# Moving the router's steps to groups 1 to 3 of a steady pass, and two GpSimd products in four instructions each

## The chip, the core and the metric

The kernel runs on one core of one Trainium2 chip. A core has a matrix engine (TensorE, PE in the profile; PEld is its weight load), a vector engine (VectorE, DVE), an activation engine (ScalarE, ACT), GpSimd (POOL) and a queue that issues DMAs (SyncE, SP). Each runs its own instruction stream in order and waits on semaphores. TensorE's results stand in PSUM, in eight banks; all else stands in SBUF. The metric is device time in microseconds (us), lower is better. A time is compared by the median of several runs.

## The reference, cut to what matters

```python
# x: 16 sequences, each 256 channels by 1024
x = x + tanh(g_xattn) * xattn(layernorm(x), ctx)      # channel attention, residual, normalisation over channels
xr = layernorm(x).reshape(-1, 1024)                   # 4096 rows ("tokens" of the second half)
probs = softmax(xr @ wr.T)                            # 8 experts
top, idx = top_k(probs, 2);  gates = top / sum(top)
h = silu(xr @ w1.T);  h = silu(h @ w3.T);  h = h @ w2.T
out = zeros_like(xr)
for k in range(2):
    out = out.at[idx[:, k]].add(gates[:, k:k+1] * h)   # idx is 0..7: only rows 0 to 7 are written
x = x + tanh(g_ffn) * out
```

Since `out` has eight rows that are not zero, the kernel sums gate times h over all 4096 rows before it multiplies by w2, once, at the end. The large matrix products are made of three products of 16-bit halves (high by high, high by low, low by high); a name that ends in `_hi` or `_lo` is such a half.

## The kernel before

**Passes and groups.** The 16 sequences go in eight pairs. A pass j does the second half (FFN) of pair j: sixteen groups of 24 matmuls of 512 columns on 512 rows, eight groups with w1 (0 to 7) and eight with w3 (8 to 15). Between the matmuls of the same pass TensorE does the first half (attention) of pair j+1, cut into fifteen stages; stage s lies in group s+1. Pass 0 also splits w3 into halves and is written apart; passes 1 to 6 are alike (a steady pass); pass 7 has no attention beside it.

**A group on the four engines.** When TensorE has finished a group (`ffn`, lines 585 to 610), ScalarE takes a tanh of the bank (L809), VectorE makes `act_t` of it (L1180), ScalarE writes `h_hi` (L815), VectorE writes `h_lo` (L1185). The banks alternate, so TensorE may start a group once L1180 of two groups before is done. Every engine's order is written out by hand: a loop over groups calls `attention`, then `ffn`, then the rest.

**The attention stages that matter here.** Stage 0 and 2: projections, moved out of PSUM by VectorE (L1132). Stage 1 and 3: softmax on VectorE (L1044 to L1058). While it runs, GpSimd fills the tile `ub` with the product of output bias and mask (L393), in stage 2 and 3 of its own order. Stage 3 and 4: `t_lo` (L1141), which TensorE's L509 waits for. Stage 5 and 6, one for each sequence of the pair: VectorE adds eight bias tiles (L1067), casts `x_hi` (L1033), and GpSimd subtracts `x_lo` = x - `x_hi` (L363). Stage 7 and 8, in groups 8 and 9: TensorE's `long_product` (L529 transposes and L533 products) makes eight tiles in four banks; it needs `x_lo` to begin, and for its fifth tile it needs VectorE to have emptied the first bank. VectorE adds the tiles up (L1082, L1086), takes statistics (L1077) and averages them (L1093); GpSimd makes coefficients from those. GpSimd also adds a bias to the residual (L376, L379) after `x_lo`.

**The router.** `ROUTER` is (6, 7, 8) in a steady pass: TensorE's 64 small matmuls (L617) stand behind group 6, VectorE's `top_two` (L1191 to L1206) behind its work of group 7, ScalarE's exponential (L820) behind its work of group 7, and VectorE's `gates` (L1211 to L1232) ahead of its FFN work of group 8, behind the eight tiles of `long_product`. `ROUTER_FIRST` is the same for pass 0. The gates are first read by `gated_sum` in group 10 (L632).

Of the kernel before, what the change touches and what calls it, by code (L numbers as in the profile page):

```python
# [22 lines left out]
ALU = mybir.AluOpType  # L23
# [9 lines left out]
P = 128  # L33
NB = 16
S = 256
T = 1024
TC = 512
# [3 lines left out]
TT = T // P  # L41
# [17 lines left out]


ROUTER_FIRST = (7, 8, 9)
ROUTER = (6, 7, 8)


H1S = 2.0 ** -16
# [4 lines left out]
def build(nc, a, out):  # L70
    ctx = ExitStack()

    def sb(name, shape, dt=F32):
        return ctx.enter_context(nc.sbuf_tensor(name, shape, dt))

    def sem(name):
        return ctx.enter_context(nc.semaphore(name))
# [13 lines left out]
    def first_pair(j):  # L91

        return isinstance(j, int) and j == 0
# [5 lines left out]
    with ctx:  # L99
# [15 lines left out]
        xs = [xbuf[:, 1, b] for b in range(2)]  # L115
        w2st = xbuf[:, :, :, :, :].rearrange("p a b c t -> p (a b c) t")
        x_hi = sb("x_hi", [P, 2, CH, T], F16)
        x_lo = sb("x_lo", [P, 2, CH, T], F16)
# [7 lines left out]
        u = [ub[:, b, :].rearrange("p (t n) -> p t n", t=TT) for b in range(2)]  # L126
# [12 lines left out]
        bo_b = sb("bo_b", [P, S])  # L139
# [13 lines left out]
        m1c = mcur[:, 0:16].rearrange("p (b t) -> p b t", b=2)  # L153
# [64 lines left out]
        sm = {n: sem(n) for n in names}  # L218
# [93 lines left out]
        def _(pool):  # L312
# [34 lines left out]
            def largest(n, k):  # L347

                pool.wait_ge(sm["w_max"], n + 1)
                pool.partition_all_reduce(sc[:, k, 1:2], sc[:, k, 0:1], P, RMAX).then_inc(sm["w_all"], 1)  # L350

            def y_largest(j, n):

                pool.wait_ge(sm["y_max"], 2 * j + 2)
                pool.tensor_tensor(pspare[:, :], minus[:, 0:1], minus[:, 0:1], ALU.mult)
                pool.partition_all_reduce(ms[:, 1, 0:n], ms[:, 0, 0:n], P, RMAX).then_inc(sm["y_all"], 1)

            def ln1(q):
                coefs(q, mv, co, CH, EPS, XS, "ln1", (sm["xs_ready"], q))

            def x_low(q, b):
                pool.wait_ge(sm["xhi_ready"], q + 1)
                pool.tensor_tensor(x_lo[:, b], xs[b], x_hi[:, b], ALU.subtract).then_inc(sm["xlo_ready"], 1)  # L363

            def add_beta(q, b, c):

                for n in (2 * c, 2 * c + 1):
                    h = slice(TC * (n % 2), TC * (n % 2) + TC)
                    if n == 0:
                        pool.wait_ge(sm["mrow_in"], 16 * (q + 1))  # L370
                        pool.wait_ge(sm["xs_ready"], q + 1)
                        pool.wait_ge(sm["gcol_set"], 1)
                        need(pool, sm["xpre_ready"], q)
                    else:
                        pool.wait_ge(sm["mtmp_step"], 7 * q + 2 * n)
                    pool.tensor_tensor(mtmp[:, :], mrow[:, h], gcol[:, 1, c:c + 1].broadcast_to([P, TC]), ALU.mult)\  # L376
                        .then_inc(sm["mtmp_step"], 1)
                    pool.wait_ge(sm["mtmp_step"], 7 * q + 2 * n + 1)
                    pool.tensor_tensor(xa[b][:, c, h], xa[b][:, c, h], mtmp[:, :], ALU.add)\  # L379
                        .then_inc(sm["mtmp_step" if n < 3 else "xpre_ready"], 1)  # L380

            def attention(j, s, jn=None):
                if s == 1 and first_pair(j):
                    largest(1, 0)
                if s == 12 and jn is not None:
                    y_largest(jn, 2)
                if s in (3, 4) and not first_pair(j):
                    ln1(2 * j + s - 3)
                if s in (2, 3):

                    b = s - 2
                    pool.wait_ge(sm["sm_copy"], 2 * j + b + 1)
                    pool.tensor_tensor(u[b], bo_b[:, :].unsqueeze(1).broadcast_to([P, TT, S]),  # L393
                                       m1c[:, b, :].unsqueeze(2).broadcast_to([P, TT, S]), ALU.mult)\
                        .then_inc(sm["ub_part"], 1)
                if s in (5, 6):
                    x_low(2 * j + s - 5, s - 5)
                if s in (1, 2) and first_pair(j):
                    add_beta(s - 1, s - 1, 0)
                    add_beta(s - 1, s - 1, 1)  # L400
                if s in (7, 8):
                    b, q = s - 7, 2 * j + s - 7
                    if s == 7 and not first_pair(j):
                        add_beta(q, b, 0)
                    coefs(q, mvc, coc, TT, EPS * XS * XS, 1.0, "cn", (sm["v_ready"], TT * q), m1c[:, b, :])
                    if s == 8 and not first_pair(j):
                        add_beta(q, b, 0)
                    if not first_pair(j):
                        add_beta(q, b, 1)
                if s in (10, 11):  # L410
                    b, q = s - 10, 2 * j + s - 10
                    coefs(q, mv2, co2, CH, EPS, XS, "ln2", (sm["xs2_ready"], q))
# [6 lines left out]
            for s in range(STAGES):  # L419
                attention(0, s, 1)  # L420
# [9 lines left out]
        def _(pe):  # L430
# [216 lines left out]
            def group(j, g, ja=None, w3=False):  # L647

                for d in range(FT):
# [5 lines left out]
                    ffn(j, g, d)  # L655
                if g == (ROUTER_FIRST if w3 else ROUTER)[0]:
                    if w3:
# [47 lines left out]
        def _(act):  # L705
# [93 lines left out]
            def attention_late(j, s, jn=None):  # L799

                if s in (13, 14) and jn is not None:
                    y_high(jn, s - 13)
                if s in (4, 5) and not first_pair(j):
                    normed(2 * j + s - 4, s - 4, co, sm["ln1_coef"], sm["xs_ready"])
# [13 lines left out]
            def gates(j):  # L818
                act.wait_ge(sm["rt_gap"], j + 1)
                act.activation(gd[:, 1, :], gd[:, 0, :], ACT.Exp, scale=fs[:, 2:3]).then_inc(sm["rt_exp"], 1)  # L820

            def group(j, g, ja=None, w3=False, jn=None):
# [11 lines left out]
                if ja is not None:  # L834
                    attention_late(ja, g - 1, jn)
                if g == (ROUTER_FIRST if w3 else ROUTER)[1]:
                    gates(j)
# [45 lines left out]
        def _(dve):  # L883
# [111 lines left out]
            def weight(i):  # L995

                (hi, lo), n, k = ((w1_hi, w1_lo), (w3_hi, w3_lo))[i // 16], i % 16, i // 16
                at = slice(512 * (n % 2), 512 * (n % 2) + 512)
                bk = wbk[i % 4] if i < 16 else wbk[2 + i % 2]
                dve.wait_ge(sm["w_hi"], i + 1)  # L1000
                dve.scalar_tensor_tensor(out=lo[:, n // 2, at], in0=bk[:, :], scalar=sc[:, k, 2:3],
                                         in1=hi[:, n // 2, at], op0=ALU.mult, op1=ALU.subtract)\
                    .then_inc(sm["w_lo"], 1)
# [231 lines left out]
            def group(j, g, ja=None, w3=False, jn=None):  # L1235
# [5 lines left out]
                if w3:  # L1241
                    for i in w3_banks(g, middle=True):
                        weight(i)
                if g == (ROUTER_FIRST if w3 else ROUTER)[2]:
                    gates(j)
# [5 lines left out]
                if jn is not None:  # L1251
                    y_next(jn, g - 1)
                if g == (ROUTER_FIRST if w3 else ROUTER)[1]:
                    top_two(j)
# [82 lines left out]
```

## Time and profile before

| | |
|---|---|
| median of 3 runs | 1243.17 us (1241.69 to 1245.37) |
| the profiled execution | 1245.78 us, of which span 1244.0 us |
| TensorE busy | 1102.8 us (89%) |
| VectorE busy | 842.8 us (68%) |
| ScalarE, GpSimd busy | 466.9 us (38%), 387.2 us (31%) |
| DMA | 52 GB/s of HBM over the span |
| chain that ended last | TensorE 42%, VectorE 34%, ScalarE 10%, GpSimd 3% |

The page gives busy time by engine, the span in 40 slices, and the chain of work that ended last: followed back from the end, at each step, to what released it. No engine holds most of that chain, so the share of busy time doesn't say what a change is worth; it is read stage by stage. The views used below are the list of waits (who waited for whom), the timeline of one engine (start in us from the span's start, duration in us, instruction, and in brackets the idle time before it with what ended it), and busy time by window.

### The profile page before, as it was taken

The numbers are of one execution on the slowest core, as the hardware profiler recorded it, in microseconds if no ns is written. First come the engines' busy times: TensorE is split into PE (matmuls) and PEld (weight loads), VectorE is DVE, ScalarE is ACT, GpSimd is POOL, SyncE is SP. The second block draws the span as 40 slices with busy tenths as digits, with TensorE's granted clock in tenths as the row PEclk, the third lists the DMA queues.
The fourth block names the chain that finished last, engine by engine and source line by source line (L and its number), as shares of the span: only waits on it lengthen the run. The fifth ranks groups of instructions, "written<-read, shape, count | busy, mean of one in ns | idle before, by whom it ended". The sixth has DMA issues, their size and how long they took to land.

```text
span 1244.0 us, 18398 instructions
## 1 busy us (share of the span) xinstructions
PE 1102.8 (89%) x6871; PEld 646.5 (52%) x6871; DVE 842.8 (68%) x1951; ACT 466.9 (38%) x762; POOL 387.2 (31%) x404
## 2 busy tenths in 40 slices
PE   1656699899989999899989999899989999799998
PEld 1445455655556546554556546554556546555553
DVE  4589567975696758865696757875696757864322
ACT  3662434234234524244234524244234524234231
POOL 2281012550255113550255113550255113540000
PEclk9977699999999999899999999899999999899999
DMA  9601300041001500041001500041001500023000
GB/s 271 169 18 73 114 1 1 2 142 62 1 1 35 170 2 1 1 150 55 1 1 34 170 2 1 1 148 57 1 1 34 170 2 1 1 86 138 1 1 1
DMA packets 35214, 65.78 MB, mean 53 GB/s; under 512 B 1758, under 2 KB 19748, under 8 KB 35132
## 3 DMA queue, kind: packets, MB, share of 16 engines
q1 hardware_dynamic: 33660, 63.25, 15.8%
q8 instruction: 66, 1.08, 0.4%
q10 hardware_dynamic: 1472, 1.31, 0.4%
q14 instruction: 16, 0.13, 0.0%
HBM read 47.75 MB, written 16.81 MB: 52 GB/s over the span
## 4 chain that ended last, share of the span: by engine, by line
PE 42%; DVE 34%; ACT 10%; issue 9%; POOL 3%; DMA 1%; ACTq 0%; DVEq 0%; POOLq 0%
PE bank L608 26%; PE bank L479 6%; DVE ub L1067 5%; DVE act_t L1180 3%; DVE ub L1086 3%; ACT h_hi L815 3%; DVE xbuf L1109 3%; DVE h_lo L1185 3%; DVE ub L1082 2%; ACT ub L786 2%; DVE xt_lo L1161 2%; PE bank L533 2%; PE bank L488 2%; DVE bst L1103 2%; DVE bst L1022 2%
## 5 line engine op out<-in xcount | busy, mean ns | idle before, releaser
L608 PE MATMUL bank<-xt_hi,w1b 128*128 128x512 f16 x1024 | 328.2, 381 | 20.4 <-DVE xt_lo L1161 14.1
L608 PE MATMUL bank<-w3b,h_hi 128*128 128x512 f16 x1024 | 310.3, 385 | 2.8 <-DVE act_t L1180 2.8
L608 PE MATMUL bank<-w3b,h_lo 128*128 128x512 f16 x512 | 196.2, 383 | 0.0
L608 PE MATMUL bank<-xt_lo,w1b 128*128 128x512 f16 x512 | 195.1, 381 | 0.0
L1185 DVE SCALAR_TENSOR_TENSOR h_lo<-act_t,h_hi 128x512 f16<-128x512 f32 x128 | 125.7, 982 | 91.5 <-ACT h_hi L815 91.5
L1180 DVE SCALAR_TENSOR_TENSOR act_t<-act_t,bank 128x512 f32<-128x512 f32 x128 | 85.9, 671 | 133.5 <-ACT act_t L809 133.2
L809 ACT ACTIVATE act_t<-bank,fs 128x512 f32<-128x512 f32 x128 | 87.4, 683 | 234.4 <-PE bank L608 234.4
L608 PEld LDWEIGHTS bank<-xt_hi,w1b 128*128 128x128 f16 x1024 | 100.4, 98 | 135.0 <-DVE xt_lo L1161 13.6
L815 ACT ACTIVATE h_hi<-act_t 128x512 f16<-128x512 f32 x128 | 80.6, 630 | 219.7 <-DVE act_t L1180 219.7
L608 PEld LDWEIGHTS bank<-w3b,h_hi 128*128 128x128 f16 x1024 | 100.6, 99 | 73.8 <-DVE act_t L1180 4.2
L393 POOL TENSOR_TENSOR ub<-bo_b,mcur 128x2048 f32<-128x2048 f32 x16 | 57.6, 3600 | 202.2 <-DVE dg L1044 202.2
L529 PE MATMUL bank<-ident,xbuf 128*128 128x128 f32 x256 | 55.1, 301 | 51.9 <-DVE ub L1086 43.6
L479 PE MATMUL bank<-wqk_hi,x_hi 128*128 128x512 f16 x256 | 87.7, 388 | 7.6 <-DVE x_hi L907 7.6
L1132 DVE SCALAR_TENSOR_TENSOR ub<-bank,ysc,qkb_b 128x512 f32<-128x512 f32 x64 | 47.3, 749 | 63.7 <-PE bank L479 63.7
L379 POOL TENSOR_TENSOR xbuf<-xbuf,mtmp 128x512 f32<-128x512 f32 x64 | 84.6, 1321 | 5.0
L333 POOL TENSOR_TENSOR co<-mv,minus 128x2 f32<-128x2 f32 x32 | 7.2, 224 | 253.0 <-DVE mv L1028 143.6
L608 PEld LDWEIGHTS bank<-w3b,h_lo 128*128 128x128 f16 x512 | 50.8, 99 | 62.6 <-issue 3.9
L709 ACT ACTIVATE xbuf<-xbuf,co 128x1024 f32<-128x1024 f32 x64 | 75.7, 1231 | 19.1 <-POOL co L345 19.1
L529 PEld LDWEIGHTS bank<-ident,xbuf 128*128 128x128 f32 x256 | 37.1, 154 | 82.5 <-DVE ub L1086 52.3
L608 PEld LDWEIGHTS bank<-xt_lo,w1b 128*128 128x128 f16 x512 | 50.2, 98 | 53.9 <-issue 0.8
L363 POOL TENSOR_TENSOR x_lo<-xbuf,x_hi 128x2048 f16<-128x2048 f32 x16 | 65.5, 4096 | 39.3 <-DVE x_hi L1033 39.3
L786 ACT ACTIVATE ub<-ub,coc 128x256 f32<-128x256 f32 x128 | 64.7, 588 | 33.9 <-POOL coc L345 33.8
(189 smaller groups left out, 1946.6 us busy)
## 6 DMA issues: line engine op xcount, KB each, us to landing
xbuf<-in_x_dram SPq DMA_DIRECT2D x16, 1024.0 KB, 5.8
out_dram<-xbuf SPq DMA_DIRECT2D x16, 1024.0 KB, 4.7
x_lo<-in_ctx_dram SPq DMA_DIRECT2D x16, 512.0 KB, 5.9
mrow<-in_mask_dram SPq DMA_DIRECT2D x16, 512.0 KB, 4.5
w1b<-in_w_dram SPq DMA_DIRECT2D x8, 512.0 KB, 7.5
w3b<-in_w_dram SPq DMA_DIRECT2D x8, 512.0 KB, 7.4
xbuf<-in_w_dram SPq DMA_DIRECT2D x1, 4096.0 KB, 13.6
ub<-in_wq_dram ACTq DMA_DIRECT2D x1, 256.0 KB
```

The source lines that it names most:

```text
L363: pool.tensor_tensor(x_lo[:, b], xs[b], x_hi[:, b], ALU.subtract).then_inc(sm["xlo_ready"], 1)
L379: pool.tensor_tensor(xa[b][:, c, h], xa[b][:, c, h], mtmp[:, :], ALU.add)\
L479: mm = pe.matmul(att[t][:, :], left[b][:, c, P * t:P * t + P], right[:, c, :], start=n == 0, stop=n == 5)
L529: pe.transpose(bk[:, P * c:P * c + P], xs[b][:, c, P * t:P * t + P], ident[:, :])
L608: mm = pe.matmul(bk[:, :], left, right, start=d == 0 and n == 0, stop=d == FT - 1 and n == 2)
L709: ins = act.activation(xs[b][:, c, :], xa[b][:, c, :], ACT.Identity, bias=c_[:, 3, c:c + 1], scale=c_[:, 2, c:c + 1])
L786: act.activation(u[b][:, t, :], u[b][:, t, :], ACT.Identity, bias=coc[:, 3, t:t + 1], scale=coc[:, 2, t:t + 1]).then_inc(sm["v_ready"], 1)
L809: act.activation(act_t[:, g % 2, :], fbk[g % 2][:, :], ACT.Tanh, scale=fs[:, 0:1] if first else fs[:, 1:2]).then_inc(sm["th_ready"], 1)
L815: act.activation(h1_hi[:, g, :] if first else h2_hi[:, g % 3, :], act_t[:, g % 2, :], ACT.Copy, scale=H1S if first else H2S).then_inc(sm[" ...
L1067: ins = dve.scalar_tensor_tensor(out=u[b][:, t, :], in0=cb[:, b, :], scalar=m2c[:, b, t:t + 1], in1=u[b][:, t, :], op0=ALU.mult, op1=ALU.add)
L1180: dve.scalar_tensor_tensor(out=buf, in0=buf, scalar=1.0, in1=fbk[g % 2][:, :], op0=ALU.add, op1=ALU.mult)\
L1185: dve.scalar_tensor_tensor(out=lo, in0=buf, scalar=H1S if first else H2S, in1=hi, op0=ALU.mult, op1=ALU.subtract).then_inc(sm["h_lo"], 1)
```

## The change

`ROUTER` becomes (1, 2, 3) for the steady passes and the last one. So TensorE's 64 small matmuls stand behind group 1, `top_two` and the exponential behind the work of group 2, and `gates` behind the attention work of group 3. Pass 0 keeps its places. GpSimd's `x_lo` subtraction and its product of bias and mask, until now one instruction of 2048 columns each, are four instructions of 512 columns; the semaphore is raised by the fourth.

```diff
-ROUTER = (6, 7, 8)
+ROUTER = (1, 2, 3)
...
             def x_low(q, b):
                 pool.wait_ge(sm["xhi_ready"], q + 1)
-                pool.tensor_tensor(x_lo[:, b], xs[b], x_hi[:, b], ALU.subtract).then_inc(sm["xlo_ready"], 1)
+                for h in range(4):
+                    n, at = h // 2, slice(TC * (h % 2), TC * (h % 2) + TC)
+                    ins = pool.tensor_tensor(x_lo[:, b, n, at], xs[b][:, n, at], x_hi[:, b, n, at], ALU.subtract)
+                ins.then_inc(sm["xlo_ready"], 1)
...
                     pool.wait_ge(sm["sm_copy"], 2 * j + b + 1)
-                    pool.tensor_tensor(u[b], bo_b[:, :].unsqueeze(1).broadcast_to([P, TT, S]),
-                                       m1c[:, b, :].unsqueeze(2).broadcast_to([P, TT, S]), ALU.mult)\
-                        .then_inc(sm["ub_part"], 1)
+                    for h in range(4):
+                        tt = slice(2 * h, 2 * h + 2)
+                        ins = pool.tensor_tensor(u[b][:, tt, :], bo_b[:, :].unsqueeze(1).broadcast_to([P, 2, S]),
+                                                 m1c[:, b, tt].unsqueeze(2).broadcast_to([P, 2, S]), ALU.mult)
+                    ins.then_inc(sm["ub_part"], 1)
```

In the changed file a line behind these edits has a number that is 3 to 5 higher.

VectorE in a steady pass, from its last work of group 7 to its first of group 8, before:

```order
L1180 SCALAR_TENSOR_TENSOR act_t<-act_t,bank 128x512
L1185 SCALAR_TENSOR_TENSOR h_lo<-act_t,h_hi 128x512
L1191 COPY lg<-bank 128x64
L1194 TENSOR_TENSOR lgs<-lg 128x32
L886 MEMSET spare 128x1
L1198 MAX top<-lgs 128x8 x4
L1201 TENSOR_TENSOR gd<-top 128x4
L1203 MAX_INDEX topi<-top,lgs 128x8 x4
L1206 CAST topf<-topi 128x8
L1081 ISA
L1082 TENSOR_TENSOR ub<-ub,bank 128x256
L1086 SCALAR_TENSOR_TENSOR ub<-bank,mcur,ub 128x256
```

The same place in the changed kernel:

```order
L1185 SCALAR_TENSOR_TENSOR act_t<-act_t,bank 128x512
L1190 SCALAR_TENSOR_TENSOR h_lo<-act_t,h_hi 128x512
L1086 ISA
L1087 TENSOR_TENSOR ub<-ub,bank 128x256
L1091 SCALAR_TENSOR_TENSOR ub<-bank,mcur,ub 128x256
```

The seven lines of `top_two` are gone from between `h_lo` of group 7 and the first tile of `long_product`. They stand in group 2 now, ahead of the projections that group 3 moves out of PSUM:

```order
L1190 SCALAR_TENSOR_TENSOR h_lo<-act_t,h_hi 128x512
L1196 COPY lg<-bank 128x64
L1199 TENSOR_TENSOR lgs<-lg 128x32
L891 MEMSET spare 128x1
L1203 MAX top<-lgs 128x8 x4
L1206 TENSOR_TENSOR gd<-top 128x4
L1208 MAX_INDEX topi<-top,lgs 128x8 x4
L1211 CAST topf<-topi 128x8
L1136 ISA
L1137 SCALAR_TENSOR_TENSOR ub<-bank,ysc,qkb_b 128x512
```

`gates` moved in the same way, from behind the tiles of group 8 to behind the four L1137 of group 3. On GpSimd, in pass 0 and in the steady passes, where the coefficients of the second normalisation are followed by both sequences' `x_lo` and the residual's bias, before and then in the changed kernel:

```order
L338 TENSOR_TENSOR co<-co,nhalf 128x2
L345 TENSOR_TENSOR co<-co 128x2
L363 TENSOR_TENSOR x_lo<-xbuf,x_hi 128x2048 x2
L370 REGISTER_ALU
L376 TENSOR_TENSOR mtmp<-mrow,gcol 128x512
```

```order
L338 TENSOR_TENSOR co<-co,nhalf 128x2
L345 TENSOR_TENSOR co<-co 128x2
L365 TENSOR_TENSOR x_lo<-xbuf,x_hi 128x512 x8
L373 REGISTER_ALU
L379 TENSOR_TENSOR mtmp<-mrow,gcol 128x512
```

Two instructions became eight at that place; nothing else moved on GpSimd.

## Rows read from the trace of the kernel before

**Rows 1.** List of waits, TensorE: total us, times, longest us.
```profile
PE bank L529 <- DVE ub L1086: 43.6, 10, 5.9
```

**Rows 2.** Windows of a steady pass: from:to, length, then busy us (instructions) by engine.
```profile
589.30:621.00 31.70, 31.70 (x180) 18.23 (x179) 20.98 (x48) 10.03 (x19) 7.48 (x6) 1.00 0.00 1
...
654.60:695.40 40.80, 40.71 (x272) 25.25 (x270) 30.63 (x88) 16.18 (x27) 21.58 (x26) 1.00 0.27 79
...
711.10:719.30 8.20, 5.61 (x34) 2.67 (x34) 5.50 (x7) 3.19 (x6) 0.00 (x0) 1.00 0.01 2
```

**Rows 3.** Timeline of TensorE, groups 6 to 8 of a steady pass.
```profile
629.81 0.17 PE L617 MATMUL bank<-wr_t,xt_hi 128*128 128x16 f16 x1
...
631.42 0.38 PE L608 MATMUL bank<-xt_hi,w1b 128*128 128x512 f16 x1
...
636.60 0.38 PE L529 MATMUL bank<-ident,xbuf 128*128 128x128 f32 x2
...
648.72 0.69 PE L529 MATMUL bank<-ident,xbuf 128*128 128x128 f32 x2 [5.87 <-DVE ub L1086]
...
654.60 0.38 PE L529 MATMUL bank<-ident,xbuf 128*128 128x128 f32 x2
```

**Rows 4.** Timeline of VectorE, groups 6 to 9 of the same pass.
```profile
632.43 3.01 DVE L1185 SCALAR_TENSOR_TENSOR h_lo<-act_t,h_hi 128x512 f16<-128x512 f32 x1 [0.69 <-ACT h_hi L815]
...
641.04 3.40 DVE L1185 SCALAR_TENSOR_TENSOR h_lo<-act_t,h_hi 128x512 f16<-128x512 f32 x1 [0.70 <-ACT h_hi L815]
...
647.74 0.41 DVE L1082 TENSOR_TENSOR ub<-ub,bank 128x256 f32<-128x256 f32 x1
...
658.84 0.18 DVE L1093 BATCH_NORM_AGGREGATE mvc<-bst 128x2 f32<-128x6 f32 x1
...
659.40 0.14 DVE L1211 TENSOR_SCALAR gd<-gd 128x4 f32<-128x4 f32 x1
...
661.00 0.69 DVE L1180 SCALAR_TENSOR_TENSOR act_t<-act_t,bank 128x512 f32<-128x512 f32 x1
...
662.99 0.41 DVE L1082 TENSOR_TENSOR ub<-ub,bank 128x256 f32<-128x256 f32 x1
...
671.76 0.18 DVE L1093 BATCH_NORM_AGGREGATE mvc<-bst 128x2 f32<-128x6 f32 x1
```

**Rows 5.** Timeline of GpSimd, the same stretch.
```profile
630.81 4.08 POOL L363 TENSOR_TENSOR x_lo<-xbuf,x_hi 128x2048 f16<-128x2048 f32 x1
639.82 4.07 POOL L363 TENSOR_TENSOR x_lo<-xbuf,x_hi 128x2048 f16<-128x2048 f32 x1 [4.93 <-DVE x_hi L1033]
```

**Rows 6.** Two lines of GpSimd, all instructions: duration ns min/median/max.
```profile
L376 POOL TENSOR_TENSOR mtmp<-mrow,gcol x64: 1031/1040/1532, 55.2 to 1103.5; 128x512 f32<-128x512 f32 x64
L393 POOL TENSOR_TENSOR ub<-bo_b,mcur x16: 3596/3602/3604, 65.0 to 1039.1; 128x2048 f32<-128x2048 f32 x16
```

**Rows 7.** Timelines of GpSimd and VectorE, first attention, ahead of pass 0.
```profile
86.48 4.25 POOL L363 TENSOR_TENSOR x_lo<-xbuf,x_hi 128x2048 f16<-128x2048 f32 x1
...
82.52 4.28 DVE L1067 SCALAR_TENSOR_TENSOR ub<-cb,mcur,ub 128x256 f32<-128x256 f32 x1
...
86.72 4.29 DVE L1067 SCALAR_TENSOR_TENSOR ub<-cb,mcur,ub 128x256 f32<-128x256 f32 x1
```

**Rows 8.** Timeline of VectorE and of TensorE, groups 3 to 5 of the steady pass.
```profile
613.42 0.69 DVE L1141 SCALAR_TENSOR_TENSOR t_lo<-bank,t_hi 128x512 f16<-128x512 f32 x1
...
614.66 0.27 PE L509 MATMUL bank<-t_hi,wv_hi 128*128 128x256 f16 x1
```

**Rows 9.** Timeline of TensorE, end of the steady pass.
```profile
696.48 0.60 PE L608 MATMUL bank<-w3b,h_hi 128*128 128x512 f16 x2 [0.47 <-DVE act_t L1180]
...
712.30 0.39 PE L608 MATMUL bank<-xt_hi,w1b 128*128 128x512 f16 x1 [1.18 <-DVE xt_lo L1161]
```

**Rows 10.** Timeline of TensorE, group 8 of pass 0.
```profile
230.24 0.44 PE L529 MATMUL bank<-ident,xbuf 128*128 128x128 f32 x2 [4.09 <-DVE ub L1086]
...
235.01 0.38 PE L529 MATMUL bank<-ident,xbuf 128*128 128x128 f32 x2
```

## The prediction

> **What bounds the kernel now.** I read the list of waits first, since no engine holds most of the chain. The one large wait of TensorE is for VectorE's L1086, the first adding-up of `long_product`: 43.6 us in ten waits, the longest 5.9 [rows 1]. Then I cut a steady pass into windows. From 589.3 to 621.0 TensorE is busy 31.70 of 31.70 us, and from 654.6 to 695.4 it is busy 40.71 of 40.80 [rows 2]: there the matmuls are the bound, and an engine beside them has room. What lies between is read engine by engine. TensorE does the router from 629.81 to 631.42, reaches `long_product` at 636.60, does four tiles, then stands for 5.87 us until 648.72, and the next two tiles take until 654.60 [rows 3]. That last number is a second loss: the four tiles ahead of the idle took 648.72 - 5.87 - 636.60 = 6.25 us, 1.56 each; the two behind it took 5.88, 2.94 each, at the lower of the two clock levels. On VectorE there are two long `h_lo`, 3.01 and 3.40 us, where the same instruction takes 0.69 elsewhere; `top_two` fills the time up to 647.74, and `gates` that from 659.40 to 661.00 [rows 4]. The long ones stand inside GpSimd's `x_lo` instructions and end 0.55 us after these [rows 4, 5]: 632.43 + 3.01 = 635.44 against 630.81 + 4.08 = 634.89, and 641.04 + 3.40 = 644.44 against 639.82 + 4.07 = 643.89. So VectorE, when both inputs lie in SBUF, waits until GpSimd's instruction is over. From about 621 us to the end of the pass the chain is VectorE's, with GpSimd and ScalarE between its steps, but TensorE is close behind.
>
> **The router's matmuls.** They cost 631.42 - 629.81 = 1.61 us [rows 3], and go from a place that was followed by TensorE's idle time into one where TensorE is the bound [rows 2]. So all that follows group 1 is later by 1.61 us, up to group 7, whose end stays where it was. VectorE's chain that begins at 621 takes the 1.61 in full: **+1.61**.
>
> **What a piece costs.** GpSimd's product of 512 columns takes 1040 ns and that of 2048 takes 3602 [rows 6]: 1.67 ns a column and 0.19 us an instruction. An `x_lo` of 4.07 us in four pieces is then 4 x ((4.07 - 0.19) / 4 + 0.19) = 4.64 us, 1.16 a piece.
>
> **First x_lo of a pass (place A).** VectorE asks 1.62 us after GpSimd starts, so it now waits for the second piece alone. But behind that `h_lo` VectorE has eight bias tiles whose inputs lie in SBUF too. The first attention shows what happens then: with two `x_lo` behind each other one bias tile gets in between, and the next one waits the whole second `x_lo`, 4.28 and 4.29 us [rows 7]. The engines take turns. So VectorE still waits for all that is left of GpSimd's work, which is now 0.56 us more: I take **+0.5**, between 0.56 lost and 2.46 gained (4.08 - 1.62) if VectorE were let through all its instructions first. `x_lo` is ready at 630.81 + 1.61 + 4.64 + 0.85 for VectorE's two turns = 637.9, and TensorE, at 636.60 as before, waits 1.3 us for it. That is hidden as long as the fifth tile waits longer.
>
> **Second x_lo (place B).** VectorE asks 641.04 - 639.82 = 1.22 us after the start, just behind the end of the first piece at 1.16. It waits for the second, to 2.32, and is done 0.55 later: 2.32 + 0.55 - 1.22 = 1.65 us instead of 3.40 [rows 4, 5]. What follows is tiles with one input in PSUM, which nothing holds up. **-1.75**, between nothing and -2.71 (all of 3.40 - 0.69), which it reaches if it slips in behind the first piece.
>
> **top_two and gates.** `top_two` leaves 644.44 to 647.74, **-3.30**; `gates` leaves 659.40 to 661.00, **-1.60** [rows 4]. In groups 2 and 3 they lie beside a TensorE that is busy throughout [rows 2]. What could be late there is `t_lo`, done at 613.42 + 0.69 = 614.11 for a matmul at 614.66 [rows 8], 0.55 us of cover. If all of `gates` lay ahead of it, TensorE would wait 1.60 - 0.55 = 1.05 us a pass; I take nothing, as VectorE waits for the projections there and `top_two` is over before the later of these, and keep 6 x 1.05 = 6.3 us for the range. ScalarE's exponential now waits for `top_two` in group 2; behind it are the projections' scalings, which wait for VectorE in any case. No DMA moves.
>
> **The wait and the clock.** The fifth tile can start at 648.72 + 1.61 + 0.5 - 1.75 - 3.30 = 645.78. The fourth ends at 637.9 + 6.25 = 644.15, so TensorE stands 1.3 and then 1.6 us instead of 5.87. At the end of the pass it stands 8.20 - 5.61 = 2.59 us within 8.2 us and keeps the full clock, 1.00 [rows 2]; so I take the full clock. TensorE's tiles then cost 5.88 - 2 x 1.56 = 2.76 us less. VectorE, which needed 658.84 - 647.74 = 11.10 us for the eight tiles of the first sequence, needs what it needs for the second, 671.76 - 662.99 = 8.77 [rows 4]: **-2.33**.
>
> **The sum.** VectorE's chain: 1.61 + 0.5 - 1.75 - 3.30 - 2.33 - 1.60 = **-6.87 us a pass**. TensorE: 648.72 - 645.78 = 2.94, and 2.76, is 5.70 us earlier at the sixth tile's end. Behind that it is full to 695.4 [rows 2], but it then waits for VectorE 0.47 and 1.18 us [rows 9], and these waits give the missing 1.17. GpSimd's coefficients and ScalarE's normalisation hang on VectorE and move with it. Six steady passes: -41.2. Pass 0 has the pieces alone: A and B give -1.25, and its own idle of 4.09 us with 235.01 - 230.24 - 2 x 1.56 = 1.65 us of low clock behind it [rows 10] may go too, so between -1.25 and -2.9; I take -2.0. In the first attention eight pieces take turns with eight tiles: between -1.3 and +2.2 (four tiles of 0.56 more), I take +0.6. Pass 7 has TensorE alone: nothing. Together -42.6. The profiled execution took 1245.78 us (span 1244.0), so 1203.2; the median of the runs lies 2.6 below it: **1200.6 us**.
>
> **Rivals.** *The clock falls all the same*, on the two short idles: for it, pass 0 lost it after 4.09 us [rows 10]; against it, the end of the pass [rows 2]. Then the 2.33 is not gained: 4.54 x 6 + 1.25 - 0.6 = 27.9, 1215 us.
>
> *GpSimd does not let go between pieces.* Then B gives nothing, A and B lose 0.56 each, TensorE stands some 4.9 us and the clock term shrinks to about 0.5: 1.61 + 1.12 - 3.30 - 0.5 - 1.60 = -2.7 a pass, with 1.7 lost elsewhere -14, 1229 us. For it: the pieces have no wait between them, as the two `x_lo` of rows 7 had. Against it: those two ran without a gap and a tile still got in [rows 7]. The Trainium skill, "GPSIMD Engine Reference", section "2.1 Instruction dispatch", says that a GpSimd core begins its share of the next instruction as soon as its share of this one is done, with no barrier in between, which would speak for this rival. By that rule the sum is this rival's; no row here has two long GpSimd instructions without any wait between them.
>
> *Slower: a piece costs more than a quarter.* Place: both `x_lo` of a pass. VectorE waits for about four pieces at A and two at B, so each us more in a piece costs it 6 us a pass, and the gain of 6.87 is gone at 1.16 + 6.87 / 6 = 2.3 us a piece; at 2.4 us a steady pass loses 0.6 and pass 0 some 5, 1252 us with the first attention. For it: `x_lo` mixes three operands in two widths, and no piece of it has been seen. Against it: 1040 ns for 512 columns, 64 times [rows 6].
>
> *The change doesn't do what it says*: the order of instructions shows that it does. What could remain is that TensorE, which is close to being the bound of the second half too, takes the gain back somewhere; that is in "no difference" below.
>
> **How the numbers follow.** The forecast 62%, with its own range 1190 (B slips in at the first piece, A free) to 1207 (`t_lo` late). The clock 18%, 1208 to 1215. GpSimd keeping the port 13%. Slower 4%, no difference 3%. The range 1188 to 1218 holds the first two, 8 in 10. A measurement of this kernel can tell 0.3% (3.7 us) from no change: faster 0.93, same 0.03, slower 0.04.
>
> **What would show it.** Right: `h_lo` of group 7 at about 1.65 us and that of group 6 near 0.7 + 0.7 with the bias tiles behind it stretched to over 1 us; no wait of 5.9 us for L1086 but one of 1 to 2, and one of about 1 for `x_lo`; clock 1.00 through group 8; a steady pass some 7 us shorter. Wrong: `h_lo` still at 3 us or more (GpSimd keeps the port); clock near 0.5 behind a short wait; a wait of TensorE at L509 or for L1132 in groups 3 to 5 (the moved steps are not hidden); `x_lo` pieces over 1.3 us.

## The result, and the profile after

The changed kernel takes **1200.16 us** (median, 1198.79 to 1201.14) where the kernel before, run beside it, takes 1243.58 (1241.69 to 1245.37): a ratio of 0.965, 95% interval 0.9633 to 0.9668. The profiled execution took 1200.52 us, its span is 1198.7. Of the 45.3 us that the span lost against 1244.0, the six steady passes together hold 41.2, pass 0 holds 3.1 and the stretch ahead of it, with the first attention, 0.9.

List of waits, TensorE, of the changed kernel (total us, times, longest), the lines that answer to [rows 1]:

```profile
PE bank L534 <- DVE ub L1091: 14.1, 8, 5.9
...
PE bank L534 <- POOL x_lo L365: 7.4, 8, 1.7
```

The 5.9 is left over from the first attention, ahead of pass 0. In a steady pass the wait of 5.87 [rows 3] has become two short ones. Timeline of TensorE in the third steady pass, the first tile of `long_product`, then the fifth:

```profile
620.52 0.44 PE L534 MATMUL bank<-ident,xbuf 128*128 128x128 f32 x2 [0.84 <-POOL x_lo L365]
...
628.07 0.44 PE L534 MATMUL bank<-ident,xbuf 128*128 128x128 f32 x2 [1.24 <-DVE ub L1091]
```

Timeline of VectorE in that pass, answering to [rows 4]: groups 6 and 7, the first `long_product` tile, the averages behind the eighth, and group 8.

```profile
613.84 1.22 DVE L1038 CAST x_hi<-xbuf 128x2048 f16<-128x2048 f32 x1
...
616.95 1.20 DVE L1190 SCALAR_TENSOR_TENSOR h_lo<-act_t,h_hi 128x512 f16<-128x512 f32 x1 [0.70 <-ACT h_hi L820]
618.08 1.38 DVE L1072 SCALAR_TENSOR_TENSOR ub<-cb,mcur,ub 128x256 f32<-128x256 f32 x1
619.38 1.37 DVE L1072 SCALAR_TENSOR_TENSOR ub<-cb,mcur,ub 128x256 f32<-128x256 f32 x1
620.67 0.47 DVE L1072 SCALAR_TENSOR_TENSOR ub<-cb,mcur,ub 128x256 f32<-128x256 f32 x1
...
623.05 1.21 DVE L1038 CAST x_hi<-xbuf 128x2048 f16<-128x2048 f32 x1
624.18 0.67 DVE L1185 SCALAR_TENSOR_TENSOR act_t<-act_t,bank 128x512 f32<-128x512 f32 x1
625.55 1.61 DVE L1190 SCALAR_TENSOR_TENSOR h_lo<-act_t,h_hi 128x512 f16<-128x512 f32 x1 [0.69 <-ACT h_hi L820]
627.08 0.41 DVE L1087 TENSOR_TENSOR ub<-ub,bank 128x256 f32<-128x256 f32 x1
...
635.85 0.18 DVE L1098 BATCH_NORM_AGGREGATE mvc<-bst 128x2 f32<-128x6 f32 x1
...
636.40 0.66 DVE L1185 SCALAR_TENSOR_TENSOR act_t<-act_t,bank 128x512 f32<-128x512 f32 x1
```

Timeline of GpSimd beside it, answering to [rows 5]: the four pieces of the first `x_lo`.

```profile
615.33 1.16 POOL L365 TENSOR_TENSOR x_lo<-xbuf,x_hi 128x512 f16<-128x512 f32 x1
616.45 1.16 POOL L365 TENSOR_TENSOR x_lo<-xbuf,x_hi 128x512 f16<-128x512 f32 x1
617.57 1.60 POOL L365 TENSOR_TENSOR x_lo<-xbuf,x_hi 128x512 f16<-128x512 f32 x1
619.14 1.33 POOL L365 TENSOR_TENSOR x_lo<-xbuf,x_hi 128x512 f16<-128x512 f32 x1
```

The two engines take turns where both inputs of VectorE's instruction lie in SBUF. `h_lo` asks inside the second piece, waits for its end at 616.45 + 1.16 = 617.61 and is done 0.54 later; the third piece is held up meanwhile (1.60). The next two bias tiles wait for one piece each, 1.38 and 1.37 instead of 0.47, and hold up the fourth piece in their turn (1.33). What `h_lo` gains, 3.01 - 1.20 = 1.81, the two bias tiles give back: 0.91 + 0.90 = 1.81.

So where did the third steady pass lose its 6.59 us (the six lost between 6.6 and 7.3, 6.87 on average)? Windows of the third steady pass of before and then of the changed kernel (from:to, length, busy us and instructions of PE, PEld, DVE, ACT, POOL, then the granted clock), and of before the two casts and the `act_t` that mark its stages:

```profile
572.32:712.30 139.98, 130.79 (x829) 76.52 (x829) 100.72 (x234) 51.36 (x83) 48.55 (x48) 0.98 0.15 46
```

```profile
554.74:688.13 133.39, 128.09 (x829) 75.05 (x829) 96.14 (x234) 51.38 (x83) 50.41 (x60) 1.00 0.14 48
```

```profile
629.32 1.22 DVE L1033 CAST x_hi<-xbuf 128x2048 f16<-128x2048 f32 x1
...
638.53 1.21 DVE L1033 CAST x_hi<-xbuf 128x2048 f16<-128x2048 f32 x1
639.67 0.67 DVE L1180 SCALAR_TENSOR_TENSOR act_t<-act_t,bank 128x512 f32<-128x512 f32 x1
```

| stage of the pass, VectorE's starts | before | after | difference | forecast |
|---|---|---|---|---|
| start to first `x_hi` | 57.00 | 59.10 | +2.10 | +1.61 |
| first to second `x_hi` (place A) | 9.21 | 9.21 | 0.00 | +0.5 |
| second `x_hi` to `act_t` of group 7 | 1.14 | 1.13 | 0 | 0 |
| that to the first tile (place B, `top_two`) | 8.07 | 2.90 | -5.17 | -5.05 |
| first tile to the averages (wait and clock) | 11.10 | 8.77 | -2.33 | -2.33 |
| averages to `act_t` of group 8 (`gates`) | 2.16 | 0.55 | -1.61 | -1.60 |
| that to the next pass | 51.30 | 51.73 | +0.43 | 0 |
| sum | 139.98 | 133.39 | -6.59 | -6.87 |

### The profile page after: what moved, and what is told of

Its sections match the earlier page's. It is cut to its first block, busy times and chain, and to the rows that moved or that the text cites. A ratio compares the mean times of both kernels' runs of the same rounds, so it can differ in the third digit from the quotient of the medians.

```text
span 1198.7 us, 18494 instructions
## 1 busy us (share of the span) xinstructions
PE 1086.2 (91%) x6871; PEld 640.0 (53%) x6871; DVE 809.0 (67%) x1951; ACT 467.3 (39%) x762; POOL 402.8 (34%) x500
## 4 chain that ended last, share of the span: by engine, by line
PE 52%; DVE 28%; ACT 9%; issue 7%; POOL 2%; DMA 1%; ACTq 0%; POOLq 0%; DVEq 0%
PE bank L613 31%; PE bank L484 6%; DVE ub L1072 5%; PE bank L538 4%; PE bank L493 3%; DVE act_t L1185 2%; DVE xbuf L1114 2%; ACT h_hi L820 2%; DVE xt_lo L1166 2%; ACT ub L791 2%; DVE bst L1108 2%; DVE bst L1027 2%; DVE ub L1091 1%; PE bank L534 1%; DVE x_hi L1038 1%
## 5 line engine op out<-in xcount | busy, mean ns | idle before, releaser
L613 PE MATMUL bank<-w3b,h_hi 128*128 128x512 f16 x1024 | 305.0, 380 | 1.4 <-DVE act_t L1185 1.4
L1190 DVE SCALAR_TENSOR_TENSOR h_lo<-act_t,h_hi 128x512 f16<-128x512 f32 x128 | 99.7, 779 | 91.5 <-ACT h_hi L820 91.5
L398 POOL TENSOR_TENSOR ub<-bo_b,mcur 128x512 f32<-128x512 f32 x64 | 64.6, 1039 | 210.5 <-DVE dg L1049 210.5
L365 POOL TENSOR_TENSOR x_lo<-xbuf,x_hi 128x512 f16<-128x512 f32 x64 | 80.0, 1281 | 36.0 <-DVE x_hi L1038 31.8
L1137 DVE SCALAR_TENSOR_TENSOR ub<-bank,ysc,qkb_b 128x512 f32<-128x512 f32 x64 | 47.1, 749 | 59.9 <-PE bank L484 59.9
L534 PE MATMUL bank<-ident,xbuf 128*128 128x128 f32 x256 | 51.2, 282 | 22.8 <-DVE ub L1091 14.1
L538 PE MATMUL bank<-m_lo,x_hi 128*128 128x256 f16 x256 | 70.8, 277 | 0.0
```

Source lines behind the costliest of these rows:

```text
L365: ins = pool.tensor_tensor(x_lo[:, b, n, at], xs[b][:, n, at], x_hi[:, b, n, at], ALU.subtract)
L398: ins = pool.tensor_tensor(u[b][:, tt, :], bo_b[:, :].unsqueeze(1).broadcast_to([P, 2, S]), m1c[:, b, tt].unsqueeze(2).broadcast_to([P, 2, ...
L538: mm = pe.matmul(bk[:, S:2 * S], left[:, b, c, P * t:P * t + P], right[:, b, c, :], start=n == 0, stop=n == 5)
L613: mm = pe.matmul(bk[:, :], left, right, start=d == 0 and n == 0, stop=d == FT - 1 and n == 2)
L1190: dve.scalar_tensor_tensor(out=lo, in0=buf, scalar=H1S if first else H2S, in1=hi, op0=ALU.mult, op1=ALU.subtract).then_inc(sm["h_lo"], 1)
```

## The experiments

Medians are of four runs each; the kernel before, run beside them in three sets, took 1243.0, 1242.8 and 1242.3 us (the changed kernel's row is the comparison above). The pass is the third steady one; "eight tiles" is the stretch from the first tile of `long_product` to the averages in that pass, with the mean granted clock in it where it was read.

| kernel | median us | ratio to before, 95% | pass | eight tiles |
|---|---|---|---|---|
| before | 1243.0 | 1 | 139.98 | 11.10, 0.70 |
| router alone | 1222.63 | 0.9819 to 0.9852 | 136.46 | 9.90, 0.83 |
| split alone | 1223.37 | 0.9819 to 0.9852 | 136.83 | 9.65, 0.82 |
| changed | 1200.16 | 0.9633 to 0.9668 | 133.39 | 8.77, 1.00 |
| first x_lo whole | 1201.55 | 0.9651 to 0.9683 | 133.10, once 135.11 | 8.76, 1.00 |
| bias product whole | 1199.80 | 0.9633 to 0.9665 | 133.56 | 8.77 |
| gates back | 1203.33 | 0.9653 to 0.9701 | 134.55 | 8.77 |
| second x_lo in 8 | 1191.53 | 0.9563 to 0.9612 | 132.67 | 8.77 |
| router alone, matmuls in the idle | 1213.07 | 0.9734 to 0.9786 | 135.39 | 8.77, 1.00 |
| both x_lo in 8 | 1196.65 | 0.9607 to 0.9655 | 133.20 | 8.96 |
| first whole, second in 8 | 1191.42 | 0.9566 to 0.9612 | 132.48 | 8.77 |

### The two parts alone

The kernel before with the router's line alone:

```diff
-ROUTER = (6, 7, 8)
+ROUTER = (1, 2, 3)
```

> The router's steps in groups 1, 2, 3; GpSimd's x_lo and bias product whole, as before. By the terms of the prediction a steady pass gives up 3.30 (top_two) and 1.60 (gates) and takes 1.61 for the matmuls, -3.29 us; TensorE's fifth tile of group 8 then comes at 647.03 and the fourth ends at 642.85, so it still stands 4.2 us, and pass 0 of before kept 1.65 us of low clock behind an idle of 4.09: the clock term is between 0 and -1.1. Six passes: -20 to -26 us, so 1217 to 1224 us. A rival, that the moved steps were mostly slowed by GpSimd and the split alone would have freed them, expects under 10 us of gain, over 1233. A second rival, that the clock follows from the router's stall and not from the length of the idle, expects the clock at full and -5.6 a pass, 1210.

The changed kernel with that line put back:

```diff
-ROUTER = (1, 2, 3)
+ROUTER = (6, 7, 8)
```

> The two GpSimd products in four instructions each; the router in groups 6, 7, 8, as before. By the terms of the prediction +0.5 (first x_lo) and -1.75 (second) make -1.25 us in each of seven passes; TensorE's idle in group 8 is still 4.6 us, so the clock falls as before. With -0.9 us of the first attention, about -10: 1234 us. Pass 0 of the changed kernel, which has the split alone, became 3.1 us shorter; a rival that takes this for every pass expects -22, 1221 us. If the two parts of the change only pay together (each alone leaves the idle long enough for the clock to fall), this run and the one with the router alone give clearly less in sum than the 43.4 us of the whole change.

Measured: 20.4 us less for the router alone, at the low end of the first theory's range, and 19.7 us less for the split alone, near the rival's number and not mine. The two sum to 40 of the 43.4 us, so the parts hardly need each other. Timeline of TensorE at the fifth tile, and windows over the eight tiles, first of the router alone and then of the split alone:

```profile
638.42 0.69 PE L529 MATMUL bank<-ident,xbuf 128*128 128x128 f32 x2 [4.09 <-DVE ub L1086]
```

```profile
637.44:647.34 9.90, 8.92 (x54) 6.35 (x55) 8.94 (x25) 0.69 (x1) 4.55 (x4) 0.83 0.01 2
```

```profile
635.74 0.48 PE L534 MATMUL bank<-ident,xbuf 128*128 128x128 f32 x1 [3.83 <-DVE ub L1091]
```

```profile
634.76:644.41 9.65, 8.67 (x54) 6.24 (x55) 8.84 (x26) 0.69 (x1) 3.63 (x4) 0.82 0.01 2
```

The idle is as forecast for the router (4.2) and shorter than forecast for the split (4.6). The clock still falls, but in this pass for less long: of the 2.33 us, 1.20 are gone with an idle of 4.09 and 1.45 with 3.83. So the clock term is not all or nothing. Nor does the length of the idle alone set it: in the fourth steady pass of the split alone TensorE waits 3.83 as well, and the clock is as low as in the kernel before. Window over that pass's eight tiles:

```profile
771.71:782.83 11.12, 10.14 (x54) 6.92 (x55) 8.94 (x26) 0.69 (x1) 3.63 (x4) 0.70 0.01 1
```

In the six passes together the eight tiles gain 7.0 us with the router alone and 5.5 with the split alone. These 5.5 are about half of the 10.6 us by which I misjudged the split; place A's +0.5, which did not come in any of seven passes, is the next. In the split alone the third pass is 3.15 us shorter: 1.45 from this, 1.79 from the second `h_lo` (1.61 for 3.40), 0.24 from a shorter `top_two`, less 0.34 ahead of the first `x_hi` (TensorE's wait behind group 0, 1.42 for 1.08). In the router alone it is 3.52 shorter, where -3.38 (`top_two`), -1.60 and -1.20 would be 6.2: the matmuls and what stands ahead of the first `x_hi` take 1.83, and TensorE, now later than VectorE in the second sequence's tiles, gives back 0.84 behind group 8.

### Is it the clock? Matmuls in the idle time

The router alone, and in each steady pass sixteen matmuls more between the fourth tile and the wait for the fifth; their result is not read.

```diff
+                    if ja is not None and not w3 and (g, d) == (FT, 4):
+                        for _ in range(16):
+                            pe.matmul(rbk[:, :], h1_hi[:, 0, 0:P], w3_hi[:, 0, 0:512], start=True, stop=True)
                     if ja is not None:
                         attention(ja, g - 1, d)
```

> The router alone moved, as in the run of that name (1222.6 us), and sixteen matmuls of 512 columns more in TensorE's idle time of 4.1 us ahead of the fifth long_product tile in the steady passes; their result goes to the router's bank and is never read. If the low clock (3.41 us in each steady pass of that run) is what makes its eight tiles 9.90 us instead of 8.77, the clock now stays at full and a pass is about 1.1 us shorter: 1222.6 - 6.8 = 1216 us, between 1214 and 1218. A rival (the tiles take longer because TensorE starts the fifth late and VectorE then finds only one tile ready at a time, at any clock): no gain, 1222 to 1225, with the clock at full.

Timeline of TensorE there, and the window over the eight tiles:

```profile
630.68 3.62 PE L655 MATMUL bank<-w3b,h_hi 128*128 128x512 f16 x16
634.94 0.44 PE L529 MATMUL bank<-ident,xbuf 128*128 128x128 f32 x2 [0.65 <-DVE ub L1089]
```

```profile
633.96:642.73 8.77, 8.12 (x59) 5.84 (x58) 8.66 (x26) 0.69 (x1) 4.55 (x4) 1.00 0.00 0
```

More work for TensorE, and a faster kernel: 1213.07 for 1222.63, slightly below the 1214 to 1218 expected. The fifth tile waits for the same instruction of VectorE, the clock stays at 1.00, and the tiles take 8.77 instead of 9.90, 1.13 less, as the theory says. The pass is 1.07 shorter, the six steady passes together 7.6. The two profiled spans differ by 9.3: pass 0 takes 1.2 back, and 2.9 lie ahead of it, where the code is the same (pass 0 starts at 144.3 here and at 147.2 there). The rival falls.

### Who waits for whom at the first x_lo

```diff
-                for h in range(4):
+                if b == 0:
+                    ins = pool.tensor_tensor(x_lo[:, b], xs[b], x_hi[:, b], ALU.subtract)
+                for h in range(4 * b):
```

> The changed kernel, with x_lo of the pair's first sequence whole again. The prediction's term for that place is +0.5 us a pass for VectorE (it waits for all of GpSimd's work, in pieces or not, and pieces are more of it); h_lo of group 6 should be 3 us again and the bias tiles behind it 0.47 each, with the second sequence's x_hi cast at the same place within 0.5 us. TensorE's wait of 0.84 us for x_lo goes; its wait for L1091 grows by as much, since VectorE's chain sets the fifth tile. So between 0 and -4 us against the changed kernel: 1196 to 1200. A rival (x_lo is what TensorE stands for, so each of the 0.84 us counts): -5 us or more, 1195. A second (the early pieces let h_lo by and that is worth the 1.8 us that h_lo gained): +6 to +12 us, 1206 to 1212.

Timeline of VectorE, group 6 to the second cast:

```profile
617.25 3.00 DVE L1192 SCALAR_TENSOR_TENSOR h_lo<-act_t,h_hi 128x512 f16<-128x512 f32 x1 [0.70 <-ACT h_hi L822]
620.18 3.24 DVE L1074 SCALAR_TENSOR_TENSOR ub<-cb,mcur,ub 128x256 f32<-128x256 f32 x8
623.35 1.21 DVE L1040 CAST x_hi<-xbuf 128x2048 f16<-128x2048 f32 x1
```

The casts stand 9.20 us apart, as in the changed kernel and in before (9.21): at this place the pieces neither cost VectorE anything nor give it anything. TensorE's wait for `x_lo` is gone, and that for the fifth tile grew from 1.24 to 2.29. The time is 1201.55 against 1200.16 with overlapping intervals: no difference, slightly above the 1196 to 1200 that I expected. The profile has a reason for the upper side: in the second of the six steady passes the clock fell behind the 2.29 us. Timeline of TensorE and window of that pass, and the window of the next, where the same wait was followed by full clock:

```profile
493.59 0.44 PE L536 MATMUL bank<-ident,xbuf 128*128 128x128 f32 x2 [2.29 <-DVE ub L1093]
```

```profile
493.59:502.05 8.46, 8.46 (x50) 5.96 (x51) 7.42 (x21) 0.44 (x1) 5.80 (x6) 0.80 0.01 2
628.36:635.80 7.44, 7.44 (x54) 5.58 (x55) 7.41 (x22) 0.69 (x1) 5.81 (x6) 1.00 0.01 2
```

That pass is 135.11 us long, the next 133.10.

### The bias product whole

```diff
-                    for h in range(4):
-                        tt = slice(2 * h, 2 * h + 2)
...
+                    pool.tensor_tensor(u[b], bo_b[:, :].unsqueeze(1).broadcast_to([P, TT, S]),
```

> The changed kernel, with the product of bias and mask whole again. In a steady pass it runs beside the softmax, in groups 2 to 4, where TensorE is busy throughout: the scores' subtraction goes from 0.58 back to 1.85 us twice, the eight products behind it from 0.41 to 0.22, 1.0 us more on VectorE, and nothing of it on the path: each steady pass within 0.1 us. In the first attention, where TensorE waits for VectorE, the eight products are 0.48 instead of 1.11 us each on average less, so the start of pass 0 can only move by -3.3 to +0.6 us. So 1197 to 1201 us. A rival (the split of this product is part of the gain): 1 us in each of seven passes, 1207 us.

1199.80 us, no difference: this edit of the change does nothing that can be measured. The run shows the turns at their plainest, in the first attention, where eight pieces of `x_lo` meet eight bias tiles. Timelines of VectorE and of GpSimd:

```profile
82.89 1.37 DVE L1070 SCALAR_TENSOR_TENSOR ub<-cb,mcur,ub 128x256 f32<-128x256 f32 x1
...
84.18 1.38 DVE L1070 SCALAR_TENSOR_TENSOR ub<-cb,mcur,ub 128x256 f32<-128x256 f32 x1
```

```profile
82.65 1.33 POOL L365 TENSOR_TENSOR x_lo<-xbuf,x_hi 128x512 f16<-128x512 f32 x1
...
83.94 1.34 POOL L365 TENSOR_TENSOR x_lo<-xbuf,x_hi 128x512 f16<-128x512 f32 x1
```

One piece, one tile, 1.29 us a round, where pieces alone follow at 616.45 - 615.33 = 1.12. There is no wait between the pieces, and VectorE gets in all the same.

### gates back in group 8

```diff
-ROUTER = (1, 2, 3)
+ROUTER = (1, 2, 8)
```

> The changed kernel with gates back in group 8 (ROUTER is 1, 2, 8); top_two stays in group 2. The prediction's term for gates is -1.60 us a pass, as VectorE's chain from the first long_product tile to the end of the pass is the bound: six passes 9.6 us longer, 1209.5 us, with act_t of group 8 1.6 us behind the last L1098 where it follows now at once, the clock at full as before and the eight tiles still 8.8 us. A rival (TensorE is close to the bound there, so gates were mostly hidden): under 0.5 us a pass, 1200 to 1203.

`act_t` of group 8 stands 2.15 us behind the first average, for 0.55, so VectorE pays the 1.60. The pass is 134.55 long, 1.16 more, and the six together are 7.5 longer. TensorE, nearly the bound in the second sequence's tiles, hides 0.4 of the 1.60 in five of the six passes, and 0.25 come back ahead of the first `x_hi` (explained under "Router's matmuls" below); TensorE's wait behind group 0, which differs from pass to pass, was 0.22 longer in this one. So the term was right for VectorE and too large by 0.65 for the pass. The medians differ by 3.2 only: the profiled run starts pass 0 at 142.2, 3.6 us ahead of the changed kernel's 145.8, in code that is the same in both. By the passes the forecast (9.6) is nearer than the rival (under 3), by the median the rival is: 1203.33 lies at its upper end.

### More pieces

The second `x_lo` in eight instructions of 256 columns, the bias product whole:

```diff
-                for h in range(4):
-                    n, at = h // 2, slice(TC * (h % 2), TC * (h % 2) + TC)
+                step = TC // 2 if b == 1 else TC
+                for h in range(CH * T // step):
+                    n, at = step * h // T, slice(step * h % T, step * h % T + step)
```

> The changed kernel with the bias product whole and with x_lo of the second sequence in eight instructions of 256 columns (the first's stays in four). At 0.19 us an instruction and 1.67 ns a column a piece is 0.62 us; h_lo of group 7 asks 1.2 us after the first begins, just behind the end of the second, waits for the third, and is 1.86 + 0.55 - 1.22 = 1.2 us long instead of 1.61, or 0.7 if it slips in at the second's end. Since VectorE's chain sets the fifth tile, TensorE's idle of 1.24 us shrinks by as much, 0.4 to 0.9 us in seven passes: 3 to 6 us, 1194 to 1197. A rival (GpSimd's longer x_lo delays what is behind it, the residual's bias, and through that VectorE): no gain, 1200 or more.

Timeline of VectorE, `h_lo` of group 7, and of GpSimd, pieces one to three:

```profile
618.63 0.69 DVE L1189 SCALAR_TENSOR_TENSOR h_lo<-act_t,h_hi 128x512 f16<-128x512 f32 x1 [0.70 <-ACT h_hi L819]
```

```profile
617.42 0.67 POOL L366 TENSOR_TENSOR x_lo<-xbuf,x_hi 128x256 f16<-128x256 f32 x1 [3.87 <-DVE x_hi L1037]
618.04 0.67 POOL L366 TENSOR_TENSOR x_lo<-xbuf,x_hi 128x256 f16<-128x256 f32 x1
618.67 1.17 POOL L366 TENSOR_TENSOR x_lo<-xbuf,x_hi 128x256 f16<-128x256 f32 x1
```

`h_lo` slips in at the second piece's end and takes 0.69, what it takes alone. The wait ahead of the fifth tile is below 0.4 us. **1191.53 us**, 8.6 below the changed kernel, below the 1194 to 1197 expected, and one of the two fastest versions here. The third steady pass is 0.72 shorter, the six together 5.0, and pass 0 gets 0.9 from the same instruction. The rest lies in the first attention and the first groups of pass 0, which differ by as much between profiled runs of the same code (below). So is it good to cut the first `x_lo` as finely (`step = TC // 2` for both)?

> As the run with the second x_lo in eight instructions (1191.5 us), and now the first x_lo too. By the taking of turns each VectorE instruction behind h_lo waits for one piece and holds up the next by 0.18 us (pieces follow at 1.30 us beside bias tiles, at 1.12 alone): with pieces of 0.63 the first x_lo is ready 6.2 us after its start instead of 5.1, and the second x_hi still comes 7.7 to 7.8 us after that start, so nothing for VectorE and 1.1 us more for TensorE, whose wait for x_lo grows from 0.84 to 1.9. Five bias tiles of about 0.9 us instead of two of 1.37. TensorE then sets the fifth tile: about 0.8 to 1.1 us a pass, 1196 to 1199, and up to 1205 if the clock falls on the longer wait. A rival (finer pieces let VectorE by sooner, as at the second x_lo): x_hi 0.5 us or more earlier and a gain, under 1190.

Timelines of VectorE (a bias tile), GpSimd (the sixth piece) and TensorE (first tile):

```profile
618.00 0.89 DVE L1071 SCALAR_TENSOR_TENSOR ub<-cb,mcur,ub 128x256 f32<-128x256 f32 x1
```

```profile
618.57 0.84 POOL L366 TENSOR_TENSOR x_lo<-xbuf,x_hi 128x256 f16<-128x256 f32 x1
```

```profile
621.08 0.44 PE L533 MATMUL bank<-ident,xbuf 128*128 128x128 f32 x2 [1.94 <-POOL x_lo L366]
```

No: 1196.65. `x_lo` now takes 6.24 us, and TensorE waits 1.94 for it, both as worked out; five bias tiles take 0.88 to 0.89, and the second cast comes at 622.42, 7.63 behind the start of `x_lo`, where it came 7.72 behind in the changed kernel. The last of this group has the first `x_lo` whole and the second in eight (in all three the bias product is whole):

> As the run with the second x_lo in eight instructions (1191.5 us), with the first x_lo whole. VectorE as there: h_lo of group 6 is 3.0 us, the bias tiles 0.47, the second x_hi at the same distance from the start of x_lo within 0.1 us. TensorE's 0.84 us for x_lo go and come back ahead of the fifth tile, about 1.1 us there. No difference, 1189 to 1194, where x_lo alone whole in the changed kernel gave 1201.6 against 1200.2. A rival (TensorE and VectorE are now equally late there, so 0.84 us less of wait counts): 4 to 5 us faster, 1187.

1191.42 us, no difference from 1191.53. TensorE's wait for `x_lo` is gone and 1.38 us stand ahead of the fifth tile. VectorE's chain sets that tile, and TensorE's earlier start moves its idle time only.

## Why the prediction was right, and where it was not

The time (1200.6 against 1200.16) was right for the reasons given. That it fits to 0.4 us is luck. The six steady passes lost 41.2 us as forecast, but by single terms that were off by up to 0.65 each and cancel. Pass 0 and the stretch ahead of it lost 2.7 more than forecast, and the 2.6 that I took off between the profiled execution and the median were 0.4 this time (1200.52 and 1200.16).

**Bound.** Right. The wait behind L1086 was VectorE's chain, and a longer chain (gates back, 1.60 more on VectorE) or a shorter one (second `x_lo` in eight, 0.92 less) made the third pass 1.16 longer and 0.72 shorter.

**Router's matmuls, +1.61.** The stretch up to the first cast is 2.10 longer. The matmuls themselves still take 1.61 (571.97 to 573.58 in the trace after). TensorE's wait behind group 0 was 0.24 longer in this pass (1.32 for 1.08). The other 0.25 belongs to `gates`. Moved to group 3, `gates` delays what VectorE does behind it. An `act_t` at 601.37 comes 0.38 later than with gates back, ScalarE is later with the `h_hi` of it and with `cb` behind that, and TensorE's product with `sblk` for the second sequence waits for `cb` (semaphore `cb_evac` in the kernel). Timelines of ScalarE and TensorE in the third steady pass of the changed kernel:

```profile
603.05 0.47 ACT L780 ACTIVATE cb<-bank,fs 128x256 f32<-128x256 f32 x1
603.66 1.10 PE L503 MATMUL bank<-wo_t,sblk 128*128 128x256 f32 x4
```

TensorE starts 0.14 after the end of `cb`; before and with gates back it starts 0.34 after it (619.22 and 601.91). With gates back the stretch, without the wait behind group 0, is 57.53, just 1.61 longer than before; in the changed kernel it is 57.78.

**Price of a piece.** 1.16 us was worked out from another instruction [rows 6] and 1.16 was measured; of 256 columns 0.62 was worked out and 0.67 measured. The rival that ends slower needed 2.3.

**Place A, +0.5.** The mechanism was right, the size was not: 0.00. I charged VectorE for the 0.56 us that four pieces take more than one. But VectorE works in the turns between the pieces, `h_lo` and two tiles, and that pays for it: I had counted these turns for `x_lo` (the 0.85) and not for VectorE. `x_lo` was ready 5.14 us after its start, for 4.64 + 0.85 = 5.49, and so TensorE waited 0.84 for it and not 1.3.

**Place B, -1.75.** -1.79.

**top_two and gates, -3.30 and -1.60.** On VectorE -3.38 (5.17 - 1.79) and -1.61. `top_two` takes only 1.77 where it went (584.45 to 586.22): in group 7 it ran beside GpSimd's bias for the residual, and its L1194 alone took 0.78, for 0.19 there. `t_lo` kept its cover, with no wait of TensorE at L514 in any steady pass. But "I take nothing" for late work was wrong by the 0.25 above, at a place that the prediction did not name. And not all of the 1.60 reaches the pass. In the second sequence VectorE now waits for TensorE, as the 0.34 here and the 0.43 us in the last stage of the table show. Timeline of VectorE, last tile:

```profile
645.92 0.42 DVE L1087 TENSOR_TENSOR ub<-ub,bank 128x256 f32<-128x256 f32 x1 [0.34 <-PE bank L538]
```

I had named waits at the pass's end as the place where TensorE would give something back; the one of 0.47 [rows 9] is 0.20 now, the one of 1.18 is still there (1.19).

**Wait and clock, -2.33.** -2.33, with 1.24 us of idle for the 1.6 expected, and clock 1.00. The run with matmuls in the idle shows that the clock is the cause of 1.13 of it, the part that the router alone still lacks; for the 1.20 between 11.10 and 9.90 this is read from the granted clock (0.70, 0.83) and was not tried. What the prediction had wrong is its form: I treated it as kept or lost, in the rival of the clock (1215) and in pass 0. The parts alone show steps in between.

**Pass 0, -2.0.** -3.14. Its router stands in groups 7, 8 and 9 (`ROUTER_FIRST`), so no `top_two` lies between `h_lo` of group 7 and the first tile. The stages measured as above: second `h_lo` -1.79, place A 0 for +0.5, eight tiles 9.99 to 8.77, -1.22 for the -0.75 that I put in. The failed steps are A again and the clock term. The low clock of pass 0 did not go: it lies ahead of the fifth tile now (0.50 from 219.78 to 223.20, behind a wait of 1.74 for `x_lo`), where VectorE is the later engine and goes from `h_lo` into the first tile without a wait. So the tiles gained 1.22 though the low clock stayed, which I did not foresee. The stretch ahead of the first cast is 67.67 before and 67.56 after; that it took 66.22 with the router alone, in code that is the same as before up to there, shows how much such a stretch can differ.

**First attention, +0.6.** The profiles give -0.9, and nothing can be read from that: with the same code up to there pass 0 starts at 145.8 and at 142.2 (changed kernel, gates back), and with both `x_lo` whole at 144.3 to 147.2. It is open.

**GpSimd keeps the port.** It does not: `h_lo` 1.20 and 1.61, both let in between pieces that have no wait between them. The rule of the Trainium skill ("GPSIMD Engine Reference", section "2.1 Instruction dispatch"), that a core starts its share of the next instruction without a barrier, says nothing about who gets the memory next; by these rows it is the engine that was waiting.

## What to carry to other kernels

When a long GpSimd instruction holds up VectorE, cutting it into pieces helps if VectorE wants in once (the second `x_lo`: 3.40 to 1.61 with four pieces, to 0.69 with eight), and next to nothing if VectorE has a queue of such instructions, where the engines alternate and VectorE is through no sooner (place A: 9.21 us with `x_lo` whole and in four pieces, 9.12 in eight). Small steps of an engine that is late in one stage cost little in a stage where another engine is full (`top_two` and `gates`: 0.25 us a pass). A term for TensorE's clock should be kept as a size with a spread, read from passes with an idle of like length, not as a yes or no. Once a wait of TensorE is only the shadow of another engine's chain, feed that chain: an earlier start of TensorE moved its idle time and no more.

## What the hardware showed that I had not expected

Where both engines work from SBUF, VectorE and GpSimd take turns instruction by instruction, without any wait in either's program, and they overlap a little: a round of a piece and a tile takes 1.29 to 1.30 us, where pieces alone follow at 1.12 and tiles alone at 0.40 (eight in 3.24), 1.52 together.

The clock after an idle of TensorE in group 8, as the mean over the eight tiles of a steady pass: after 5.87 us it is 0.70 or 0.71 in all six passes of before; after 4.09 (router alone) 0.82 or 0.83 in all six; after 3.83 (split alone) 0.82 or 0.83 in five and 0.70 in one. After 2.29 the clock fell in one of six passes, and after 1.94 (both `x_lo` in eight) in one too. With 1.38 and less no steady pass lost it. In pass 0 a wait of 1.74 us behind `x_lo` lost it in the changed kernel, split alone, bias product whole and gates back, and not with the second `x_lo` in eight (1.00 from 215.70 to 219.10). What decides between passes that look alike is open. Filling 3.6 us of idle with matmuls that nobody reads was worth 7.6 us in six passes.
